# Queries and keys of an audio transformer copied from SBUF to SBUF instead of through DRAM

**Trace summary.** One profiled execution on the slowest core, in us unless ns is written; L12 is line 12 of the kernel. 1 busy time (PEld: TensorE's weight loads), 2 busy tenths in 40 slices (PEclk: granted clock), 3 DMA queues, 4 the chain that ended last, 5 costly groups with the idle time before them and its releaser, 6 DMA issues.

```text
span 175.9 us, 4938 instructions; the slowest of 8 cores (174.1 to 175.9 us)
## 1 busy us (share of the span) xinstructions
PE 164.3 (93%) x1525; PEld 127.2 (72%) x1525; DVE 137.3 (78%) x655; ACT 120.4 (68%) x262; POOL 84.7 (48%) x231
## 2 busy tenths in 40 slices
PE   7998997989999999999999999999999999988980
PEld 3457874558667786988888799789778878775570
DVE  7495999998497869759896987779979997357851
ACT  2227887457967977887788788967776788942230
POOL 5150299798731865187464817561413333131420
PEclk9999999999999999999999999999999999999997
DMA  4858436764766688536733663375622001001003
GB/s 77 218 126 213 132 103 171 185 159 111 177 183 161 178 182 192 156 87 151 158 89 78 151 175 87 101 188 111 172 71 67 0 4 47 0 0 47 0 12 87
DMA packets 16051, 20.28 MB, mean 115 GB/s; under 512 B 3615, under 2 KB 15703, under 8 KB 16023
## 3 DMA queue, kind: packets, MB, share of 16 engines
q1 hardware_dynamic: 15459, 19.51, 44.5%
q10 hardware_dynamic: 564, 0.43, 1.2%
HBM read 12.24 MB, written 7.68 MB: 113 GB/s over the span
## 4 chain that ended last, share of the span: by engine, by line
PE 71%; DVE 16%; ACT 4%; issue 4%; POOL 3%; DVEq 0%; ACTq 0%
PE logits_ps L824 7%; PE back_ps L904 6%; PE score_ps L778 6%; PE logits_ps L826 5%; PE mix_ps L855 5%; PE front_ps L758 4%; PE mix_ps L853 4%; PE back_ps L952 4%; PE back_ps L935 4%; DVE masked L1594 3%; PE logits_ps L828 3%; PE score_ps L1019 3%; PE front_ps L764 3%; PE mix_ps L869 2%; PE mix_ps L733 2%
## 5 line engine op out<-in xcount | busy, mean ns | idle before, releaser
L1594 DVE CUSTOM_DVE_ANT_0 masked<-score_ps,later 125x125 bf16<-125x125 f32 x192 | 57.1, 349 | 6.1 <-PE score_ps L781 5.5
L1185 ACT ACTIVATE probs<-logits_ps 125x375 f32<-125x375 f32 x96 | 41.8, 484 | 9.9 <-PE logits_ps L828 9.2
L824 PE MATMUL logits_ps<-later_keys_t,ident_b 125*125 125x250 bf16 x96 | 27.5, 286 | 0.6 <-ACT queries L1174 0.4
L1174 ACT COPY queries<-logits_ps 12x1000 bf16<-12x1000 bf16 x24 | 23.6, 984 | 6.2 <-PE logits_ps L804 4.9
L826 PE MATMUL logits_ps<-queries,keys 108*125 108x250 bf16 x96 | 26.1, 272 | 0.0
L778 PE MATMUL score_ps<-keys,queries 96*125 96x250 bf16 x96 | 24.8, 281 | 0.8 <-DVE peak L1594 0.5
L828 PE MATMUL logits_ps<-queries,keys 108*125 108x125 bf16 x96 | 20.9, 218 | 0.0
L1314 POOL TENSOR_TENSOR left<-whole,parts 128x250 f32<-128x250 f32 x21 | 13.7, 654 | 14.7 <-ACT parts L1160 14.7
L781 PE MATMUL score_ps<-keys,queries 96*125 96x125 bf16 x96 | 19.9, 219 | 0.0
L824 PEld LDWEIGHTS logits_ps<-later_keys_t,ident_b 125*125 125x125 bf16 x96 | 12.9, 135 | 7.0 <-ACT probs L1185 2.6
L778 PEld LDWEIGHTS score_ps<-keys,queries 96*125 96x125 bf16 x96 | 12.9, 134 | 6.5 <-DVE peak L1594 3.4
(11 more groups left out here) (191 smaller groups left out, 380.7 us busy)
## 6 DMA issues: line engine op xcount, KB each, us to landing
parts_kept<-parts SPq DMA_DIRECT2D x32, 187.5 KB, 3.8
queries<-parts_kept SPq DMA_DIRECT2D x48, 93.8 KB, 2.3
keys<-parts_kept SPq DMA_DIRECT2D x24, 125.0 KB, 2.6
keys<-parts_kept SPq DMA_DIRECT2D x24, 62.5 KB, 2.4
out<-result SPq DMA_DIRECT2D x7, 168.0 KB
w_i<-in_w_t SPq DMA_DIRECT2D x2, 576.0 KB, 10.0
frames<-in_frames SPq DMA_DIRECT2D x8, 93.8 KB, 5.1
wqk<-in_wqk ACTq DMA_DIRECT2D x1, 288.0 KB, 5.1
```

The source lines that it names most:

```text
L824: mm(bank[:, 0:NT], ident_b[0:TB, 0:TB], later_keys_t[:], start=True, stop=False, skip_group_check=True)
L1174: nc.scalar.copy(queries[r % 2][rows, g * GROUP:(g + 1) * GROUP, :].rearrange("p h (b n) -> p h b n", n=TB), turned[:, :, 0:TB].unsqueeze( ...
L1185: nc.scalar.activation(probs[G % 2][:, j, :], logits_ps[0:TB, m % 2, 0:TRI], ACT.Exp, scale=HD ** -0.5).then_inc(exp_done, 1)
L1594: last = v.tensor_tensor_reduce(masked[n % 2][:, keys_of], score_ps[0:TB, n % 2, keys_of], later[:, TB - b * TB:2 * TB], 1.0, MASKED, ALU. ...
```

**Starting point.**

| | before |
|---|---|
| time, median of 3 runs | 177.82 us (177.54 to 178.75) |
| profiled execution | 177.78 us, span 175.9 us |
| busy PE / DVE / ACT / POOL | 164.3 / 137.3 / 120.4 / 84.7 us |
| DMA packets, bytes | 16051, 20.28 MB |
| HBM read / written | 12.24 / 7.68 MB |
| chain that ended last | PE 71%, DVE 16%, ACT 4%, issue 4%, POOL 3% |

**Computes.**

```python
# per row: 250 frames of 100 samples, hop 160
power = abs(rfft(frames * window)) ** 2
h = log(power @ mel_filters.T + 1e-6) @ dct.T @ w_proj + b_proj       # [250, 192]
n = layernorm(h)
q, k, v = n @ wq.T + bq, n @ wk.T + bk, n @ wv.T + bv                 # 12 heads of 16
h = h + softmax(causal(q @ k.T / 4)) @ v @ wo.T
c = clip(round(layernorm(h) / 0.02), -128, 127)                       # 8-bit codes
g = gelu_lut[clip(round((c @ W1.T + b1) * M1) - 10, -128, 127) + 128] # 768 wide
h = h + (g + 120) @ W2.T * 1e-4 + b2
```

**Patch.** The DRAM buffer is gone. For each row, twelve transfers go from `parts` to `queries` and `keys`, each one slot of 16 partitions with all twelve heads, from 64 source partitions of 1500 bytes. The wait for them is one semaphore per row buffer and no longer one per group. The copies of a row wait for all logits of the row two before. The places of all five engines are new, and the last store is divided anew between SyncE and ScalarE.

```diff
+SLOT_PARTS = ((0, 0, 1, 0, 1, 2), (0, 1, 0, 2, 1, 0))
-PE_MEL = (3, 9, 12, 17, 21, 27, 32, 35)
-PE_EMBED = (4, 16, 20, 24, 28, 31, 34, 37)
+PE_MEL = (3, 9, 13, 17, 21, 27, 30, 33)
+PE_EMBED = (4, 16, 20, 24, 28, 32, 35, 40)
-PE_BASE = 61
+PE_BASE = 76
-PE_SCORES = (41, 42, 44, 45, 47, 48, 52, 54, 56, 58, 66, 67, 77, 78, 80, 83, 84, 87, 88, 91, 92, 95,
-    104, 105, 108, 109, 112, 114, 121, 125, 127, 131, 132, 141, 143, 149, 151, 156, 157, 164, 165,
+PE_SCORES = (39, 42, 43, 44, 45, 46, 48, 51, 52, 54, 62, 63, 66, 67, 69, 73, 74, 79, 80, 86, 89, 91,
+    93, 95, 117, 118, 123, 124, 128, 129, 133, 135, 137, 141, 146, 147, 153, 154, 160, 162, 165,
...
-DVE_LOOKUP = (21, 23, 25, 27, 28, 30, 36, 43)
-DVE_BASE = 47
+DVE_LOOKUP = (21, 23, 24, 26, 27, 39, 41, 52)
+DVE_BASE = 56
-DVE_MAXIMA = (32, 33, 34, 35, 38, 39, 40, 42, 45, 46, 48, 49, 51, 52, 53, 54, 56, 57, 58, 59, 63,
+DVE_MAXIMA = (29, 30, 32, 33, 36, 37, 38, 40, 43, 44, 45, 46, 49, 50, 51, 53, 55, 57, 58, 59, 61,
...
-            def keep_first(r):
+            def copy_parts(r, which):
 
                 p = r % 2
+                for side, dst in enumerate((queries[p], keys[p])):
+                    for slot, part in enumerate(SLOT_PARTS[side]):
+                        if part in which:
+                            sp.dma_start(
+                                dst[slot * HD:(slot + 1) * HD].rearrange("p h n -> p (h n)"),
+                                parts[p][side * 64:(side + 1) * 64, part].rearrange("p g n -> p (g n)")
+                                ).then_inc(copies_in[p], 16)
+
+            def copy_first(r):
+
                 if r >= 2:
-                    for g in range(GROUPS):
-                        sp.wait_ge(copies_in[p][g], GROUP_LOADS * (r // 2))
+                    sp.wait_ge(logits_done, HEADS * (r - 1))
                 sp.wait_ge(part0_ready, GROUPS * (r + 1))
...
-            def keep_rest(r):
-
-                p = r % 2
+                copy_parts(r, (0,))
+
+            def copy_rest(r):
+
                 sp.wait_ge(part2_ready, GROUPS * (r + 1))
...
-            def bring_copies(G):
...
+                copy_parts(r, (1, 2))
...
-                if h % GROUP == 0:
-                    pe.wait_ge(copies_in[p][h // GROUP], GROUP_LOADS * (r // 2 + 1))
+                if h == 0:
+                    pe.wait_ge(copies_in[p], ROW_COPIES * (r // 2 + 1))
...
                 if r >= 2:
-                    act.wait_ge(parts_out[r % 2], ROW_STORES * (r // 2))
+                    act.wait_ge(copies_in[r % 2], ROW_COPIES * (r // 2))
...
-            act.dma_start(out[LAST, 1, TB_EVEN:TB], result[TB_EVEN:TB, LAST, 1]
+            act.dma_start(out[LAST, 1, 0:TB_EVEN], result[0:TB_EVEN, LAST, 1]
                           ).then_inc(result_out, 16)
```

More of the change, by code:

```diff
@@ L58 @@
 ACT_CHUNKS = (2, 3, 5)
-PE_SPECTRUM = (0, 5, 7, 10, 13, 19, 25, 29)
-PE_MEL = (3, 9, 12, 17, 21, 27, 32, 35)
-PE_EMBED = (4, 16, 20, 24, 28, 31, 34, 37)
+PE_SPECTRUM = (0, 5, 7, 10, 14, 19, 25, 29)
+PE_MEL = (3, 9, 13, 17, 21, 27, 30, 33)
+PE_EMBED = (4, 16, 20, 24, 28, 32, 35, 40)
 PE_MEL_OUT = 1
@@ L66 @@
 PE_QKV = 6
-PE_BASE = 61
[L68 to L72, removed]
-PE_SCORES = (41, 42, 44, 45, 47, 48, 52, 54, 56, 58, 66, 67, 77, 78, 80, 83, 84, 87, 88, 91, 92, 95,
[4 rows of a table removed]
-PE_SHIFT = (55, 65, 76, 90, 101, 116, 122, 142, 162, 176, 191, 203, 224, 237, 249, 270, 283, 299,
-    311, 325, 339, 344, 363, 374)
@@ L80 @@
-PE_LOGITS = (59, 60, 62, 63, 70, 71, 74, 75, 81, 82, 85, 86, 96, 97, 99, 103, 110, 111, 117, 118,
[4 rows of a table removed]
[L85 to L96, removed]
+PE_BASE = 76
+PE_MASK = 11
+PE_TURN = (8, 26, 41, 61, 101, 132, 192, 231)
+PE_PROJECT = (12, 15, 18, 31, 34, 36, 47, 49, 53, 68, 72, 81, 103, 114, 119, 148, 152, 158, 196,
+    208, 213, 236, 245, 252)
@@ new lines @@
+PE_VALUES = (22, 23, 37, 38, 57, 58, 85, 87, 125, 126, 168, 170, 218, 220, 259, 261)
+PE_SCORES = (39, 42, 43, 44, 45, 46, 48, 51, 52, 54, 62, 63, 66, 67, 69, 73, 74, 79, 80, 86, 89, 91,
[4 rows of a table added]
+PE_SHIFT = (50, 65, 78, 92, 97, 104, 136, 149, 164, 181, 193, 205, 227, 243, 260, 272, 286, 297,
+    316, 329, 342, 356, 371, 381)
+PE_LOGITS = (55, 56, 59, 60, 70, 71, 75, 77, 83, 84, 88, 90, 96, 98, 100, 105, 106, 109, 110, 113,
[4 rows of a table added]
+PE_MIX = (64, 82, 94, 108, 120, 127, 151, 166, 183, 199, 221, 224, 244, 262, 271, 292, 305, 310,
+    333, 344, 355, 372, 382, 389)
@@ new lines @@
+PE_BACK = (99, 102, 130, 134, 187, 191, 228, 235, 276, 280, 313, 317, 359, 364, 391, 392)
+PE_TURN2 = (107, 138, 195, 242, 289, 322, 370)
+PE_OUT = (111, 112, 142, 143, 203, 204, 253, 254, 295, 296, 327, 328, 373, 374, 396, 398)
+PE_CODES = (131, 182, 222, 270, 311, 349, 385)
+PE_FFN1 = (150, 157, 163, 188, 194, 202, 226, 232, 237, 275, 285, 288, 315, 326, 332, 353, 360, 365,
+    388, 390, 393)
+PE_FFN2 = (175, 176, 209, 210, 248, 249, 300, 301, 340, 341, 377, 379, 397, 399, 406, 407)
+PE_LAST_TURN = (394, 395)
@@ L97 @@
+PE_LAST_CODES = (400, 401)
+PE_LAST_FFN1 = (402, 403, 404, 405)
 PE_END = 408
 FILL_FIRST = 8
-FILL_AT = (1, 1, 4, 4, 5, 34, 38, 38, 38, 38, 38, 40, 40, 41, 43, 45, 50, 50, 76, 88, 88, 397, 397, 397,
-    397, 398, 398, 399, 406, 406, 406, 406)
-ACT_TABLES = 29
+FILL_AT = (1, 1, 4, 4, 5, 37, 37, 37, 37, 37, 37, 44, 45, 45, 45, 45, 45, 46, 54, 54, 54, 400, 400, 400,
+    400, 400, 400, 400, 401, 401, 401, 406)
+ACT_TABLES = 28
 ACT_POWER = (0, 3, 4, 6, 9, 14, 19, 22)
-ACT_LOG = (1, 5, 8, 12, 16, 20, 25, 28)
@@ L105 @@
[L105 to L111, removed]
[4 rows of a table removed]
-ACT_RAW = (45, 52, 57, 75, 78, 83, 96, 102, 106, 126, 129, 131, 147, 154, 156, 170, 174, 178, 191,
-    195, 204, 213, 218, 219)
@@ L118 @@
[L118 to L121, removed]
+ACT_LOG = (1, 5, 8, 12, 16, 20, 23, 26)
+ACT_HID = (2, 11, 15, 18, 21, 25, 30, 32)
+ACT_PART0 = (7, 10, 13, 24, 27, 29, 33, 34, 36, 44, 47, 51, 71, 73, 76, 88, 91, 97, 121, 123, 126,
+    139, 142, 146)
+ACT_VALUES = (17, 31, 39, 59, 81, 107, 131, 156)
+ACT_SHIFT = (35, 43, 50, 57, 62, 66, 82, 89, 98, 105, 112, 122, 132, 141, 149, 157, 163, 171, 178,
+    185, 192, 199, 207, 213)
@@ L122 @@
+ACT_EXP = (37, 38, 40, 41, 45, 46, 48, 49, 53, 54, 55, 56, 60, 61, 63, 64, 65, 69, 70, 72, 74, 75,
[4 rows of a table added]
+ACT_RAW = (42, 52, 58, 67, 77, 80, 90, 99, 106, 119, 129, 130, 140, 150, 155, 168, 174, 177, 186,
+    193, 198, 208, 214, 219)
+ACT_MIXED = (68, 83, 116, 143, 167, 181, 206)
+ACT_SIGNS1 = (94, 113, 133, 162, 184, 200, 220)
+ACT_SIGNS2 = (100, 120, 138, 164, 189, 205, 222)
+ACT_LAST_MIXED = (221, 223)
 ACT_LAST_SIGNS = (224, 225)
@@ L126 @@
 DVE_OWN = 2
-DVE_LATER = 14
+DVE_LATER = 13
 DVE_KEYS = (4, 5, 6, 7, 9, 10)
@@ L131 @@
 DVE_QKV = 11
-DVE_LOOKUP = (21, 23, 25, 27, 28, 30, 36, 43)
-DVE_BASE = 47
-DVE_STATS = (8, 16, 18, 19, 22, 24, 26, 29)
-DVE_PARTS = (13, 15, 17)
-DVE_NORM = (12, 20, 31, 41, 61, 85, 109, 135)
-DVE_MAXIMA = (32, 33, 34, 35, 38, 39, 40, 42, 45, 46, 48, 49, 51, 52, 53, 54, 56, 57, 58, 59, 63,
[4 rows of a table removed]
[L142 to L156, removed]
+DVE_LOOKUP = (21, 23, 24, 26, 27, 39, 41, 52)
+DVE_BASE = 56
+DVE_STATS = (8, 16, 18, 19, 22, 25, 28, 31)
+DVE_PARTS = (14, 15, 17)
+DVE_NORM = (12, 20, 34, 47, 67, 83, 116, 133)
+DVE_MAXIMA = (29, 30, 32, 33, 36, 37, 38, 40, 43, 44, 45, 46, 49, 50, 51, 53, 55, 57, 58, 59, 61,
[4 rows of a table added]
+DVE_JOIN = (35, 42, 48, 54, 60, 65, 76, 84, 93, 100, 105, 112, 126, 135, 142, 151, 158, 165, 175,
+    184, 192, 199, 207, 214)
+DVE_DIVIDE = (66, 68, 78, 81, 113, 115, 132, 137, 157, 164, 178, 181, 206, 210, 221, 222)
+DVE_ATTN = (69, 88, 118, 145, 167, 187, 215)
+DVE_STATS2 = (70, 89, 120, 146, 169, 189, 216)
+DVE_CODES = (75, 94, 124, 150, 173, 194, 218)
+DVE_CODES_T = (87, 110, 128, 154, 177, 200, 219)
+DVE_STEPS = (92, 114, 131, 160, 183, 204, 220)
+DVE_STEP = (99, 117, 138, 166, 190, 211, 223)
+DVE_RESULT = (107, 122, 144, 172, 197, 217, 228)
+DVE_LAST_ATTN = (224, 226)
+DVE_LAST_STATS = (225, 227)
+DVE_LAST_CODES = (229, 230)
+DVE_LAST_CODES_T = (231, 232)
+DVE_LAST_STEPS = (233, 234)
 DVE_LAST_RESULT = (235, 236)
@@ L161 @@
 POOL_MASK = 1
[L162 to L169, removed]
+POOL_ROOT = (2, 3, 4, 5, 6, 12, 15, 17)
+POOL_LEFT = (7, 9, 14, 20, 23, 26, 31, 34, 38, 43, 46, 49, 57, 60, 65, 71, 75, 76, 84, 88, 91)
+POOL_PART2 = (10, 13, 18, 22, 25, 29, 33, 36, 40, 45, 50, 54, 61, 63, 67, 73, 80, 82, 86, 90, 93)
+POOL_PART1 = (8, 11, 16, 21, 24, 28, 32, 35, 39, 44, 48, 51, 59, 62, 66, 72, 77, 81, 85, 89, 92)
+POOL_SPLIT = (19, 27, 30, 37, 41, 42, 53, 55, 58, 64, 69, 70, 79, 83, 87, 96, 97, 98, 101, 102, 104,
+    106, 107, 108)
+POOL_ROOT2 = (47, 56, 74, 94, 99, 103, 109)
+POOL_BASE = (52, 68, 78, 95, 100, 105, 110)
 POOL_LAST_ROOT = (111, 112)
@@ L172 @@
 POOL_END = 115
[L174 to L178, removed]
+SP_DIRECT_FIRST = (4, 6, 8, 10, 12, 16, 19, 21)
+SP_DIRECT_REST = (5, 7, 9, 11, 14, 17, 20, 23)
+SP_RESULT = (13, 15, 18, 22, 24, 25, 26, 27)
 SP_WEIGHTS = (0, 1, 2, 3)
-SP_END = 52
+SP_END = 28
```

(48 more changed lines are left out.)

**Effect.** Change in run time: +12.9%.

The changed kernel takes 203.06 us (200.81 to 205.99, 4 runs) against 178.28 us before: ratio 1.1294, 95% interval 1.1232 to 1.1355. It is 25 us slower; the forecast was 175.6 us. The medians are over all runs, the ratio over the fast ones alone (202.27 and 200.81 us for the changed kernel), since some executions show a lower granted clock and take a little longer whatever the kernel.

What follows compares the result with a forecast made beforehand. TensorE, saturated from 70 to 100 us, left only the front to gain: first score 3.5 to 4 us earlier, about 2.5 reaching the end, less a few tenths a row for coarser waits; net about -2.2, 175.6 us, range 172.6 to 179.8.

Steps and rivals of the forecast that it cites:

- The middle of the kernel can't get shorter, since TensorE is busy 29.99 of 30 us there.: From 70 to 100 us: no matmul is taken away, so this stretch keeps its length and the gain must come from the front.
- A coarser wait costs a few tenths of a microsecond a row.: Each row's copies wait for all twelve heads two rows before, scores come in lumps: TensorE may lose a few tenths per row.
- The new order of the places costs nothing itself.: Order of the engines' work: the prediction gave it no cost, only that it lets the first score start earlier.
- At worst, copies of 8 to 9 us hold up ScalarE's parts and the scores, 0.7 us a row, 180.5 us.: Strongest case for slower: issue plus landing delays six rows by about 0.7 us each, eating the front's gain and more.
- The first row waits for its queries and keys; without the round trip its first score comes 3.5 to 4 us earlier, and 2.5 us reach the end.: Front, row 0: twelve issues of 0.5 us, the last near 25 us, landing near 28; busy DVE gives part back.
- The new order lets TensorE use the earlier start.: Front: the last embedding and three pieces of lookup setup move behind the first score, allowing it 3.5 to 4 us earlier.
- Halving the bytes is worth nothing itself.: Whole kernel: halving the bytes moved was given no gain of its own.

**Why the prediction was wrong.**

The main cause of the 25 us is the refill of the buffers of queries and keys. With two buffers, a row's twelve copies can't start before all twelve heads of the row two before have their logits, and then take 12 us (7.0 until the issue of the twelfth begins, 4.6 until it has landed); in the kernel before, four loads followed each group of four heads as soon as it was free. A third buffer takes the refill off the path and leaves every copy as it is. In the new places (the order of the engines' work in the changed kernel) it alone brought 203.06 down to 190.98 us, and the result stores moved behind the copies in SyncE's list brought that to 186.98 us (one run). In the old places, with the stores moved, it brought 226.65 (one run) down to 178.29 us, which is the 178.10 us of the kernel before within the interval (ratio 0.9981 to 1.0087). So of the 25 us, 12 are the refill, 4 the stores in front of the copies, and 8.7 (186.98 against 178.29) the new order of the engines' work. These shares hold in the new places. In the old places the refill costs 48.4 us, since the new order leaves 10.0 to 12.2 us between a row's last logits and the first score of the row two later, and the old one 5.6 to 8.9.

- *The middle of the kernel can't get shorter, since TensorE is busy 29.99 of 30 us there.* Right, and only half of it used: a stretch without idle time is also one in which a new wait has nothing to hide behind. The forecast looked for its gain at the front and gave the middle a few tenths.
- *A coarser wait costs a few tenths of a microsecond a row.* This is the step that failed. The rows of the kernel before were there to price it: the loads of row 4's first group went at 71.12 us, 18.4 us before its first score at 89.51. Waiting for the whole row two before puts the start behind the logits at 82.43, and a refill of 12 us then ends near 94.5, about 5 us late for that row. Measured, the refill cost 8.2 us a row in the old order (a pace of 23.3 us with two buffers, 15.1 with three), and together with the stores in front of the copies 2.2 in the new one (19.0 against 16.8).
- *The new order of the places costs nothing itself.* The forecast had no term for it. With the refill off the path, it took a pace of 16.8 us a row where the old order took 15.1, and 8.7 us in all.
- *At worst, copies of 8 to 9 us hold up ScalarE's parts and the scores, 0.7 us a row, 180.5 us.* The mechanism was named and mis-sized: 12 us of copies, and 2.2 us a row with the stores' share. ScalarE waited 11.2 us in all to overwrite parts that were still being copied, with TensorE's next projection behind it; before, the store to DRAM freed them whether or not the destination was free.
- *The first row waits for its queries and keys; without the round trip its first score comes 3.5 to 4 us earlier, and 2.5 us reach the end.* This failed too. In the kernel before, no instruction waited for these loads up to 33 us: TensorE came to its first score at 31.99 us through other work. With the new places and the old round trip the first score came at 29.70 us, with the direct copies at 31.77. They weren't the shorter way: the first score now needs all twelve heads' copies, a transfer of one slot took 0.594 us to issue in the median, not the 0.5 that the forecast took, and the first of twelve went at 19.43 us, so that the last was issued at 27.73, not near 25; it landed later too (medians of 3.4 and 3.8 us against the 2.3 us of a load). Of the three pieces of lookup setup that the forecast saw moved behind the first score, two stood behind it before. The Trainium skill (DMA: Bandwidth & Descriptors, "Issuing engines are not separate DMA queues") calls the sequencer's time to initiate a DMA usually small relative to the DMA itself. For one copy the trace agrees, 0.59 us against 3.4 to 3.8; of a refill of twelve in a row, 7.0 of 12 us pass before the last one starts. The bytes count as well: with half of them in each copy, and as many issues, the landing was 2.4 us and the kernel took 191.78 us (one run).
- *The new order lets TensorE use the earlier start.* It relies on it. With the last embedding moved behind the first score, TensorE of the changed kernel stood 2.44 us. With the third buffer in the same places it stood 2.46 us on the slowest core, which was then granted 0.50 (1.2 instead of 2.4 GHz) from 31 to 37 us; core 5 of the same run stood 2.05 us, kept 1.00 and finished 2.7 us earlier. The Trainium skill (TensorE: Matmul & The Clock Gate, Part 1) tells of a clock gate with these two levels that follows how busy TensorE has been; the rows of the slowest core agree.
- *Halving the bytes is worth nothing itself.* Held for the traffic to HBM: with 4.57 MB of it instead of 19.92, the best of these kernels equals the one before.

Left open: which of the new places cost the 8.7 us. The slow clock at the front is worth at most 2.7 us of them, by the two cores; on core 5, where the clock stayed full, 7.9 us are left (182.4 against 174.5 us), and no run changed the places of one engine alone. It isn't shown either what moving the stores alone gives with two buffers in the new places.

**What to carry to other kernels.**

For each buffer of a ring, note when it becomes free, how long its refill takes from that moment, and when the next use comes. A coarser wait is free only as long as the refill still fits into the margin that it leaves; in a saturated stretch what goes beyond goes into the time once a row. In the order of the kernel before, a margin of 18.4 us, for a wait by groups, became 7.1 us against 12 of refill. A copy in DRAM that looks like a detour can be what frees the source early; here it could be taken away without loss only with another buffer in its place, and then there was no gain either. And a list of issues in order is part of a schedule: the same copies took 211.29 us with result stores queued ahead of them and 178.29 with the stores behind.

**What the runs showed of the hardware.**

- An SBUF to SBUF transfer of 93.8 KB in 64 pieces of 1500 bytes took 0.594 us to issue and landed after 3.4 to 3.8 us (medians of 48), with several in flight; at half the bytes 2.4 us, the issue nearly the same (0.578 us).
- A wait that stands in SyncE's list holds all transfers behind it: 16.8 us for one result (116.5 to 133.3 us), with copies of the next row behind it. The Trainium skill (DMA: Bandwidth & Descriptors, "Anatomy of one DMA — SWDGE (gpsimd) path") says that a semaphore wait happens on the issuing sequencer before dispatch, and the DMA engines don't wait; SyncE's queue here agrees. With three buffers, moving the stores behind the copies and nothing else gave 33.0 us in the old places and 4.0 in the new (one run).
- In one run of the kernel with the third buffer and the new places, TensorE stood 2.46 us before 31.73 on one core, and its granted clock was 0.50 from 31 to 37 us; on another core it stood 2.05 us before 31.23, and the clock stayed at 1.00. The first core took 185.1 us, the second 182.4.
